# Two context tiles loaded behind the residual input of a fused decoder layer, with new engine orders

## Chip, cores and metric

The kernel runs on all 8 cores of one Trainium2 chip, one batch element on each; the weights are the same for all. The metric is the device time of one execution in microseconds, set by the slowest core; the median of the runs is quoted. The cores exchange nothing.

## The reference

One post-norm decoder layer on x (8 x 112 x 1024) with a context of 375 rows for each batch element, in float32:

```python
x = _layernorm(x + _L0_attn_ref(x, L0_attn_Wq, L0_attn_Wk, L0_attn_Wv, L0_attn_Wo), axis=-1)
x = _layernorm(x + _L0_xattn_ref(x, ctx_4096), axis=-1)
x = _layernorm(x + _L0_ffn_ref(x, L0_ffn_weight, L0_ffn_bias, L0_ffn_lora_A, L0_ffn_lora_B, L0_ffn_lora_start_indices), axis=-1)
```

The attention has 16 heads of 64 features, rotary embedding and a causal mask. The cross attention takes scores x @ key^T with the context as key and value, without projections: softmax over 375 rows, then times the context. The last part is one 1024 x 1024 linear layer with bias plus a low-rank term of rank 16, whose adapter depends on the batch index.

## The kernel before

The weights come as 40 chunks of 512 KB, `w_all[c]`, four for each of ten stages: the two column halves of q and k (q0, k0, q1, k1), v, o and the feed-forward layer (f0, f1). Chunks 0 to 15 are q and k, 16 to 23 v, 24 to 31 the output projection, 32 to 39 the feed-forward layer. A chunk holds 256 input features by 512 columns. Twelve of them fit in a ring of slots: `load_w` waits, from chunk 12 on, until PE has used the chunk that held the slot (`wait_used`, counted by the semaphores `used`).

float32 precision is kept by splitting. ScalarE rounds a raw chunk into `w_hi` (`round_w`, L635), VectorE subtracts to give `w_lo` in the raw chunk's place (`rest_w`, L805). PE then does high(c), weights high by activations high and low (L299), and low(c), weights low by activations high (L311). Ten chunks (`NATIVE`) are multiplied unsplit, in native float32 (L322). The activations are split in the same way. The tiles of the context are `ct` (by token, three tiles of 128 x 1024, 512 KB each) and `cf` (by feature, two halves of 752 KB). `ct` has its row mean taken away: `ctx_mean` sums (L862), `round_ct` and `rest_ct` split (L659, L869). The means also go, turned, into a rank-one correction of the cross scores (`turn_means`, `correct`, L410).

The five engines' programs are written out by hand, one call after another, with semaphores between them; each engine runs its list strictly in order. All loads but the identity go through SyncE's queue. Its order is: x by feature (`x_t`), chunks 0 to 8, ct 0, tables, chunks 9 to 23, ct 1, chunks 24 and 25, ct 2, chunks 26 to 31, cf in two halves, the residual input by token (`x_in_sb`), chunks 32 and 33, the low-rank inputs, chunks 34 to 39.

After the output projection VectorE adds the residual: `add_attention` (z, L880) needs `x_in_sb`. Then `turn_z` transposes, `round_z` and `rest_z` split, `cscore_high` and `cscore_low` multiply with cf (L391), `correct` closes the bank, `cross_top` (L915, L918) takes the maximum, `cross_exp` (L663) the exponential. `keep_warm` (L418) issues matmuls whose result nobody reads while PE waits. `turn_cp` and `mix` (L425, L436) give the context sum, `add_mix` (L934) adds the scaled residual, `turn_z2`, `round_z2` and `rest_z2` split again, and `ffn` (L465), `low_rank` and `add_low` fill three banks (f0, fa, fb). The residual of the last part is put into the weights: `add_residual` (L820) adds an identity block to the raw chunks 32, 33, 38 and 39 before `round_w` may round them. Statistics (`stat_y`, L897), `measure`, GpSimd's power (L1093), `set_back` and `set_y` (L668, L972) end it. For the self-attention, `top`, `exponentials`, `normalise`, `turn_prob`, `keep_prob_t` and `head_out` stand between the weight products.

A product's name in `OPENS` starts a bank and in `CLOSES` ends it; `LAST_CHUNK` says which chunk's use a reader of the bank waits for.

Of the kernel before, what the change touches and what calls it, by code (L numbers as in the profile page):

```python
# [42 lines left out]
KK = 2  # L43
# [12 lines left out]
OPENS = ("hi0", "hi4", "hi8", "hi12", "hi18", "hi20", "hi25", "hi28", "cs0h", "mx0a", "mx1c", "fbhh1",  # L56
          "f0hh0", "fahh1",)
CLOSES = ("hi2", "lo4", "lo10", "lo14", "lo17", "hi23", "hi26", "lo31", "corr", "mx0d", "mx1a", "fblh3",
          "f0lh1", "falh3",)
LAST_CHUNK = (2, 4, 10, 14, 17, 23, 26, 31,)  # L60
# [16 lines left out]
def build(nc, x_tok, x_feat, w_all, ctx_tok, ctx_feat, lora_a, lora_b_bias, starts, route, rotary_causal, identity, out):  # L77
    st = ExitStack()
    with st:
# [17 lines left out]
        def sems(name, count):  # L97
# [73 lines left out]
        x_t_in, x_in, ident_in, tables_in, route_in, a_in, b_in, out_done = [  # L171
            sem(n) for n in ("x_t_in", "x_in", "ident_in", "tables_in", "route_in", "a_in", "b_in", "out_done")]
# [56 lines left out]
        def _(sp):  # L229
# [5 lines left out]

            def load_ct(c):
                sp.dma_start(ct[c][:, :], ctx_tok[c]).then_inc(ct_in[c], 16)
# [24 lines left out]
            load_w(*range(32, 34))  # L262
# [8 lines left out]
        def _(pe):  # L271
# [43 lines left out]
            def native(c):  # L315
# [3 lines left out]
                need(x_t_in, 16)  # L319
# [177 lines left out]
            for _ in range(WARM_UP):  # L497
                pe.matmul(WARM[:, :], warm[:, 0:P], warm[:, :], start=True, stop=True)  # L498
            native(0)
            native(1)  # L500
            native(3)
            native(2)
            high(4)
            high(5)
            low(5)
            native(6)
            high(7)
            low(7)
            low(4)
            high(8)  # L510
            low(8)
            turn_qk(0)
            native(9)
            turn_qk(1)
            high(10)
            mask_scores(0)
            high(11)
            score(0)
            low(11)
            native(12)  # L520
            low(10)
            high(13)
            high(14)
            low(13)
# [638 lines left out]
```

## Time and profile before

| | |
|---|---|
| median of 3 runs | 113.71 us (113.69 to 114.29) |
| profiled execution | 113.46 us |
| span of its slowest core (core 1) | 111.7 us |
| spans of the eight cores | 109.2 to 111.7 us |
| busy, core 1 | PE 95.5, DVE 78.0, ACT 57.1 us |
| bytes moved, core 1 | 26.24 MB, mean 235 GB/s |

The span runs from the first to the last instruction of a core; the 1.76 us between it and the execution's time lie around it. A row of the profile names the line, the engine, the operation, the tile written and the tiles read, the count, and in brackets the idle time of the engine before it with what ended it. PE is TensorE, DVE VectorE, ACT ScalarE, POOL GpSimd, SPq the queue of SyncE. The page's costliest groups of split work:

```profile
L805 DVE TENSOR_TENSOR w_lo<-w_raw,w_hi 128x1024 fp32r<-128x1024 f32 x30 | 35.7, 1221 | 12.1 <-ACT w_hi L635 11.9
L635 ACT ACTIVATE w_hi<-w_raw 128x1024 fp32r<-128x1024 f32 x30 | 31.2, 1057 | 23.7 <-DMA w_raw<-w_all 22.8
...
L862 DVE TENSOR_REDUCE ct_sum<-ct 128x1 f32<-128x1024 f32 x3 | 3.6, 1214 | 1.8 <-DMA ct<-ctx_tok 1.8
```

The last column but one is busy us in total and the mean ns of one; after the second bar stands the idle time before the group and what ended most of it.

### The profile page before, as it was taken

The page shows a single profiled execution, that of the slowest core. Times are in us where ns is not written, and L with a number is a line of the kernel's source. Part 1 is how long each engine was busy: PE and PEld are TensorE (multiplying, and loading weights), DVE is VectorE, ACT ScalarE, POOL GpSimd, SP SyncE. Part 2 cuts the span into 40 slices and gives each one's busy share as a digit, 9 for nine tenths or more (in the row PEclk, how much of TensorE's full clock was granted, in tenths as well). Part 3 has the DMA queues.
Part 4 walks back from the last instruction along what each step waited for, and adds up shares of the span by engine and source line. Part 5 has one row for each costly group of instructions (what it writes and reads, how often), then busy time and mean ns, then how long its engine had stood idle before and what let it go on. Part 6 is the DMA issues. An engine that isn't in the chain of part 4 may idle for free.

```text
span 111.7 us, 1312 instructions; the slowest of 8 cores (109.2 to 111.7 us)
## 1 busy us (share of the span) xinstructions
PE 95.5 (85%) x463; PEld 62.7 (56%) x463; DVE 78.0 (70%) x126; ACT 57.1 (51%) x96; POOL 3.0 (3%) x10
## 2 busy tenths in 40 slices
PE   4948798999999979999919999969979999999600
PEld 2303234555666547776516677738758689886400
DVE  1012007759999596989399995579998899978640
ACT  5030033335637587479945796765088989000030
POOL 1000000000000000000000000000100000410010
PEclk9999999999999999999996799999999999999975
DMA  2979898999999999999999999999994000000014
GB/s 30 235 237 323 273 355 301 313 357 329 304 314 346 352 342 327 327 330 307 318 320 329 315 328 252 232 257 242 324 411 197 6 0 0 0 0 0 0 37 128
DMA packets 7813, 26.24 MB, mean 235 GB/s; under 512 B 1024, under 2 KB 1504, under 8 KB 7808
## 3 DMA queue, kind: packets, MB, share of 16 engines
q1 hardware_dynamic: 7536, 25.88, 74.5%
q10 hardware_dynamic: 272, 0.30, 0.9%
q8 instruction: 3, 0.05, 0.2%
q14 instruction: 2, 0.02, 0.0%
HBM read 25.71 MB, written 0.46 MB: 234 GB/s over the span
## 4 chain that ended last, share of the span: by engine, by line
DMA 47%; PE 15%; DVE 10%; issue 10%; ACT 6%; SPq 5%; POOL 1%; POOLq 1%; ACTq 0%
DMA w_raw<-w_all 31%; DMA ct<-ctx_tok 16%; PE bank L299 8%; DVE w_lo L805 5%; SPq L234 5%; ACT w_hi L635 3%; PE bank L311 2%; DVE ct_sum L862 2%; PE bank L322 2%; POOL ln L1093 1%; PE bank L366 1%; ACT ct_hi L659 1%; ACT y L668 1%; PE bank L348 1%; DVE z L934 1%
## 5 line engine op out<-in xcount | busy, mean ns | idle before, releaser
L805 DVE TENSOR_TENSOR w_lo<-w_raw,w_hi 128x1024 fp32r<-128x1024 f32 x30 | 35.7, 1221 | 12.1 <-ACT w_hi L635 11.9
L635 ACT ACTIVATE w_hi<-w_raw 128x1024 fp32r<-128x1024 f32 x30 | 31.2, 1057 | 23.7 <-DMA w_raw<-w_all 22.8
L322 PE MATMUL bank<-w_raw,x_t 128*112 128x512 f32 x40 | 18.7, 598 | 3.4 <-DMA w_raw<-w_all 3.4
L322 PEld LDWEIGHTS bank<-w_raw,x_t 128*112 128x112 f32 x40 | 6.7, 176 | 11.7 <-issue 8.3
L299 PE MATMUL bank<-w_hi,xz_hi 128*112 128x512 f32 x28 | 12.1, 432 | 0.7 <-ACT w_hi L635 0.7
L299 PE MATMUL bank<-w_hi,xz_lo 128*112 128x512 f32 x28 | 11.0, 394 | 0.0
L311 PE MATMUL bank<-w_lo,xz_hi 128*112 128x512 f32 x28 | 9.6, 435 | 0.2
L668 ACT ACTIVATE y<-bank,ln 112x256 f32<-112x256 f32 x2 | 1.0, 559 | 12.1 <-DVE ln L910 12.1
L299 PEld LDWEIGHTS bank<-w_hi,xz_hi 128*112 128x112 f32 x28 | 4.9, 174 | 3.7 <-ACT w_hi L635 1.8
L299 PE MATMUL bank<-w_hi,hz_hi 128*112 128x512 f32 x16 | 6.9, 432 | 0.0
L299 PE MATMUL bank<-w_hi,hz_lo 128*112 128x512 f32 x16 | 6.8, 424 | 0.0
L498 PE MATMUL bank<-warm 128*128 128x512 f32 x8 | 5.4, 834 | 1.5 <-DVE warm L987 1.5
L311 PEld LDWEIGHTS bank<-w_lo,xz_hi 128*112 128x112 f32 x28 | 4.6, 175 | 3.0 <-DVE w_lo L805 1.1
L805 DVE TENSOR_TENSOR xz_lo<-x_t,xz_hi 128x448 fp32r<-128x448 f32 x2 | 1.2, 622 | 6.6 <-ACT xz_hi L635 6.6
L299 PEld LDWEIGHTS bank<-w_hi,xz_lo 128*112 128x112 f32 x28 | 4.9, 176 | 1.4 <-issue 0.3
L653 ACT ACTIVATE prob<-bank,shift 112x112 f32<-112x112 f32 x16 | 5.4, 356 | 0.0
L1093 POOL TENSOR_TENSOR ln<-ln,minus_half 112x1 f32<-112x1 f32 x3 | 2.6, 855 | 103.4 <-DVE ln L905 103.4
L465 PE MATMUL bank<-w_lo,hz_hi 128*112 128x256 f32 (+1 forms) x24 | 5.3, 331 | 0.0
L465 PE MATMUL bank<-w_hi,hz_hi 128*112 128x256 f32 (+1 forms) x24 | 5.3, 328 | 0.0
L862 DVE TENSOR_REDUCE ct_sum<-ct 128x1 f32<-128x1024 f32 x3 | 3.6, 1214 | 1.8 <-DMA ct<-ctx_tok 1.8
L659 ACT ACTIVATE ct_hi<-ct,ct_back 128x1024 fp32r<-128x1024 f32 x3 | 3.4, 1140 | 2.6 <-DVE ct_back L864 2.6
L465 PE MATMUL bank<-w_hi,hz_lo 128*112 128x256 f32 (+1 forms) x24 | 4.7, 319 | 0.0
(123 smaller groups left out, 152.3 us busy)
## 6 DMA issues: line engine op xcount, KB each, us to landing
w_raw<-w_all SPq DMA_DIRECT2D x40, 512.0 KB, 15.9
ct<-ctx_tok SPq DMA_DIRECT2D x3, 512.0 KB, 16.8
cf_raw<-ctx_feat SPq DMA_DIRECT2D x2, 752.0 KB, 16.9
x_t<-x_feat SPq DMA_DIRECT2D x1, 448.0 KB, 6.1
x_in_sb<-x_tok SPq DMA_DIRECT2D x1, 448.0 KB, 19.7
a_raw<-lora_a SPq DMA_DIRECT2D x1, 256.0 KB, 20.8
b_raw<-lora_b_bias SPq DMA_DIRECT2D x1, 256.0 KB, 21.0
out<-y SPq DMA_DIRECT2D x2, 112.0 KB, 2.1
```

The lines of the kernel that those rows point to most:

```text
L234: sp.dma_start(w_raw[c % RING][:, :, :], w_all[c]).then_inc(w_in[c % RING], 16)
L299: last = pe.matmul(ACC[g][0:S, :], a[:, KK * ck + kk, :], w_hi[c % RING][:, kk, :], start=(name in OPENS and kk == 0 and a is hi), stop=(n ...
L311: last = pe.matmul(ACC[g][0:S, :], hi[:, KK * ck + kk, :], w_lo[c % RING][:, kk, :], start=(name in OPENS and kk == 0), stop=(name in CLOS ...
L322: last = pe.matmul(ACC[g][0:S, :], x_t[:, KK * ck + kk, :], w_raw[c % RING][:, kk, :], start=(name in OPENS and kk == 0), stop=(name in CL ...
L465: last = pe.matmul(FFN[p], a[:, KK * ck + kk, :], w[c % RING][:, kk, cols], start=(name in OPENS and kk == 0), stop=(name in CLOSES and kk ...
L498: pe.matmul(WARM[:, :], warm[:, 0:P], warm[:, :], start=True, stop=True)
L635: return act.activation(to, frm, ACT.Copy)
L653: last = act.activation(prob[:, a, i, :], ATTN[a][0:S, i * S:i * S + S], ACT.Exp, bias=shift[:, a, i:i + 1], accum_out=total[:, a, i:i + 1])
L659: act.activation(ct_hi[c][:, :], ct[c][:, :], ACT.Identity, bias=ct_back[:, c:c + 1]).then_inc(ct_steps[c], 1)
L805: return dve.tensor_tensor(to, a, b.bitcast(F32), ALU.subtract)
L862: dve.tensor_reduce(ct_sum[:, c:c + 1], ct[c][:, :], AX.X, ALU.add).then_inc(ct_steps[c], 1)
L1093: pool.tensor_tensor(ln[i][:, 3:4], ln[i][:, 2:3], minus_half[:, :], ALU.pow).then_inc(ln_steps[i], 1)
```

## The change

Loads: `x_t` comes in two halves of four feature tiles each, the second behind chunk 1, each with a semaphore of its own. All three ct tiles leave the weight stream: ct 0 stands between the halves of cf, ct 1 and ct 2 behind `x_in_sb`, ahead of chunk 32. Tables come after chunk 7.

Moved between engines: `ctx_mean` from VectorE (reduction and multiplication) to ScalarE (a copy in place with accumulated sum, and a scaled copy). `normalise` is split: VectorE takes the reciprocals (`invert`), the scaling of group 0 is done by ScalarE in four activations, that of groups 1, 2 and 3 still by VectorE in one operation. `keep_qk` of q0 and k1 goes to ScalarE. `keep_v(0)`, `keep_prob_t(0)` and `(1)`, and `round_heads(0)` go to VectorE. ScalarE's two activations that write y are one of 512 columns.

Orders: every engine's list is permuted. On PE, the first product is chunk 1, low(8) stands behind low(13), native(18) behind low(22), turn_means behind cscore_low(0), all three `keep_warm` ahead of `turn_cp`, and the 36 feed-forward products, the low-rank ones and the closing ones are in a new order. `keep_warm` names two more semaphores. On VectorE, `add_residual(33)` stands ahead of `rest_ct(1)` and `cross_top`. The count of matmuls is unchanged.

```diff
 NATIVE = (0, 1, 2, 3, 6, 9, 12, 15, 18, 21,)
-LAST_CHUNK = (2, 4, 10, 14, 17, 23, 26, 31,)
+LAST_CHUNK = (2, 7, 8, 14, 18, 20, 26, 29,)
...
+            def load_x(n):
+                sp.dma_start(x_t[:, fours(n), :], x_feat[:, fours(n), :]).then_inc(x_t_in[n], 16)
+
...
-            sp.dma_start(x_t[:, :, :], x_feat).then_inc(x_t_in, 16)
-            load_w(*range(0, 9))
+            load_x(0)
+            load_w(*range(0, 2))
+            load_x(1)
+            load_w(*range(2, 8))
+            sp.dma_start(tables[:, :, :], rotary_causal).then_inc(tables_in, 16)
+            load_w(*range(8, 32))
+            load_cf(0)
             load_ct(0)
-            sp.dma_start(tables[:, :, :], rotary_causal).then_inc(tables_in, 16)
-            load_w(*range(9, 24))
-            load_ct(1)
-            load_w(*range(24, 26))
-            load_ct(2)
-            load_w(*range(26, 32))
-            load_cf(0)
             load_cf(1)
             sp.dma_start(x_in_sb[:, :], x_tok).then_inc(x_in, 16)
+            load_ct(1)
+            load_ct(2)
             load_w(*range(32, 34))
             load_low()
             load_w(*range(34, 40))
...
             def keep_warm():
                 need(z_steps[1], Z_SET)
+                need(z_steps[0], Z_ROUNDED)
+                need(cf_steps[0], CF_ROUNDED)
...
-            def set_y(q):
+            def set_y():
                 act.wait_ge(ln_steps[2], BACK_SET)
-                act.activation(y[:, quarter(q)], QUARTER[q], ACT.Identity, bias=ln[2][:, 4:5],
-                               scale=ln[2][:, 3:4]).then_inc(y_set[q], 1)
+                act.activation(y[:, half(0)], FFN["f0"], ACT.Identity, bias=ln[2][:, 4:5],
+                               scale=ln[2][:, 3:4]).then_inc(y_set[0], 1)
...
+            def ctx_mean(c):
+                act.wait_ge(ct_in[c], 16)
+                act.activation(ct[c][:, :], ct[c][:, :], ACT.Copy, accum_out=ct_sum[:, c:c + 1]).then_inc(ct_steps[c], 1)
+                act.wait_ge(ct_steps[c], CT_SUMMED)
+                act.activation(ct_back[:, c:c + 1], ct_sum[:, c:c + 1], ACT.Copy, scale=-1.0 / D).then_inc(ct_steps[c], 1)
+
+            def normalise(a):
+                act.wait_ge(prob_steps[a], INVERTED)
+                for i in range(GROUP):
+                    last = act.activation(prob[:, a, i, :], prob[:, a, i, :], ACT.Copy, scale=inv[:, a, i:i + 1])
+                last.then_inc(prob_steps[a], 1)
+
...
+            round_cf(0)
+            ctx_mean(0)
+            round_cf(1)
+            round_ct(0)
+            round_z(0)
+            ctx_mean(1)
+            ctx_mean(2)
+            round_z(1)
+            round_ct(1)
             keep_means()
...
+            rest_ct(0)
+            measure(0)
             rest_z(1)
-            measure(0)
+            add_residual(33)
+            rest_ct(1)
+            set_back(0)
+            cross_top()
+            rest_low(0)
+            rest_ct(2)
+            add_residual(32)
             choose()
...
```

The products' order on PE around chunk 8, and at the end of the last stage, after the change (one call to a line in the code, here run together):

```
native(12) high(11) mask_scores(0) high(10) score(0) low(10) high(13) low(11) low(13) low(8) native(15)
...
ffn("f0","lh",1) ffn("fb","lh",3) ffn("fa","hh",3) ffn("fa","lh",3) ffn("fa","lh",2) ffn("fb","hh",1) ffn("fb","lh",2)
```

VectorE from cross_top on, after the change:

```
cross_top() rest_low(0) rest_ct(2) add_residual(32) choose() rest_cp(1) rest_cp(0) cross_invert() rest_w(35) add_mix(0)
rest_w(32) stat(1,0) add_mix(1) rest_z2(0) stat(1,1) rest_w(36) rest_z2(1) measure(1) add_residual(38) add_residual(39)
keep_deviation() rest_w(37) rest_low(1) rest_w(34) keep_low() rest_w(39) rest_w(33) rest_w(38) stat_y(0) ...
```

## Rows read from the trace of the kernel before

**Rows 1.** The list of cores: span from first to last instruction, mean granted TensorE clock.

```profile
core 1: 111.7 us, clock 0.965
```

**Rows 2.** The page's 40 slices of 2.79 us: busy tenths of DVE and DMA.

```profile
DVE  1012007759999596989399995579998899978640
...
DMA  2979898999999999999999999999994000000014
```

**Rows 3.** Timeline, DVE, core 1: start us, us, line, operation, [idle before <-releaser].

```profile
73.30 0.69 DVE L880 TENSOR_TENSOR z<-bank,x_in_sb 112x512 f32<-112x512 f32 x1 [1.96 <-DMA x_in_sb<-x_tok]
...
79.10 0.15 DVE L939 CAST starts_f<-starts_i 64x4 f32<-64x4 int32 x1
...
79.89 1.27 DVE L869 SCALAR_TENSOR_TENSOR ct_lo<-ct,ct_back,ct_hi 128x1024 fp32r<-128x1024 f32 x1
81.33 0.55 DVE L915 TENSOR_REDUCE ctop<-bank 112x1 f32<-112x375 f32 x1 [0.18 <-PE bank L410]
81.91 0.16 DVE L918 TENSOR_TENSOR cshift<-ctop,ln 112x1 f32<-112x1 f32 x1
...
85.74 0.49 DVE L820 TENSOR_TENSOR w_raw<-w_raw,ident 128x128 f32<-128x128 f32 x2
87.00 0.75 DVE L934 SCALAR_TENSOR_TENSOR z<-bank,cfactor,x 112x512 f32<-112x512 f32 x1 [0.77 <-PE bank L436]
...
92.69 3.49 DVE L805 TENSOR_TENSOR w_lo<-w_raw,w_hi 128x1024 fp32r<-128x1024 f32 x3
...
104.95 0.76 DVE L897 BATCH_NORM_STATS2 y_stats<-bank 112x6 f32<-112x256 f32 x2 [0.31 <-PE bank L465]
```

**Rows 4.** The same timeline for ACT, core 1.

```profile
81.30 1.06 ACT L635 ACTIVATE w_hi<-w_raw 128x1024 fp32r<-128x1024 f32 x1 [1.22 <-DMA w_raw<-w_all]
...
82.78 0.64 ACT L663 ACTIVATE cprob<-bank,cshift,ln 112x375 f32<-112x375 f32 x1
...
87.02 0.80 ACT L706 ACTIVATE x<-z,ln 112x512 f32<-112x512 f32 x1
...
107.12 1.02 ACT L668 ACTIVATE y<-bank,ln 112x256 f32<-112x256 f32 x2 [12.07 <-DVE ln L910]
```

**Rows 5.** Timelines of core 6: a row of DVE, then one of ACT.

```profile
72.25 0.69 DVE L880 TENSOR_TENSOR z<-bank,x_in_sb 112x512 f32<-112x512 f32 x1 [1.36 <-DMA x_in_sb<-x_tok]
...
105.35 1.02 ACT L668 ACTIVATE y<-bank,ln 112x256 f32<-112x256 f32 x2 [12.06 <-DVE ln L910]
```

**Rows 6.** The same two rows of core 7.

```profile
72.30 0.69 DVE L880 TENSOR_TENSOR z<-bank,x_in_sb 112x512 f32<-112x512 f32 x1 [2.18 <-DMA x_in_sb<-x_tok]
...
106.78 1.02 ACT L668 ACTIVATE y<-bank,ln 112x256 f32<-112x256 f32 x2 [12.07 <-DVE ln L910]
```

**Rows 7.** Stretches: core 1's 60 to 67 us, then core 7's 72 to 78 us.

```profile
core 1: us, PE busy (x) PEld busy (x) DVE busy (x) ACT busy (x) POOL busy (x), PEclk, DMA share, GB/s
60.00:67.00 7.00, 7.00 (x38) 5.06 (x37) 6.86 (x7) 6.21 (x9) 0.00 (x0) 0.79 1.01 324
...
72.00:78.00 6.00, 4.70 (x20) 4.12 (x21) 5.05 (x8) 2.57 (x4) 0.00 (x0) 0.72 1.04 307
```

**Rows 8.** Timeline of SyncE's queue, core 1: weight chunks 32 and 33.

```profile
54.38 1.09 SPq L234 DMA_DIRECT2D w_raw<-w_all  x2
```

**Rows 9.** DMA issues of core 1 in 55.2:55.6 and 49.6:50.0; last number: us to landing.

```profile
w_raw<-w_all SPq DMA_DIRECT2D x1, 512.0 KB, 23.0
...
w_raw<-w_all SPq DMA_DIRECT2D x1, 512.0 KB, 10.6
```

**Rows 10.** Timeline of PE, core 1, columns as in rows 3.

```profile
8.84 3.66 PE L322 MATMUL bank<-w_raw,x_t 128*112 128x512 f32 x8 [1.98 <-DMA w_raw<-w_all]
...
58.16 0.60 PE L356 MATMUL bank<-ident,prob 112*112 112x112 f32 x4 [2.29 <-DVE prob L852]
...
67.16 1.54 PE L311 MATMUL bank<-w_lo,hz_hi 128*112 128x512 f32 x6
68.54 0.39 PE L299 MATMUL bank<-w_hi,hz_hi 128*112 128x512 f32 x1
...
89.35 1.16 PE L465 MATMUL bank<-w_hi,hz_hi 128*112 128x256 f32 x6
```

More of the change, by code:

```diff
@@ L529, in _ @@
-            turn_prob(0)
-            turn_qk(3)
-            turn_prob(1)
-            high(19)
-            mask_scores(1)
-            low(16)
-            score(1)
-            high(20)
-            low(20)
-            high(17)
-            high(16)
-            low(19)
-            low(17)
+            high(14)
+            high(16)
+            low(16)
+            high(17)
+            turn_qk(3)
+            low(17)
+            turn_qk(2)
+            turn_prob(1)
+            native(21)
@@ L542, in _ @@
+            mask_scores(1)
+            low(19)
+            score(1)
+            turn_prob(0)
+            high(19)
+            low(22)
+            native(18)
             high(22)
             low(23)
-            native(21)
             head_out(0)
-            turn_prob(2)
-            low(22)
-            turn_prob(3)
-            high(23)
-            turn_means()
-            high(25)
+            high(20)
+            high(23)
+            turn_prob(3)
+            low(20)
+            high(25)
@@ L569, in _ @@
+            low(27)
+            high(26)
+            high(31)
+            high(27)
+            low(26)
+            high(30)
+            low(31)
+            turn_z(0)
+            low(30)
+            high(29)
             cscore_high(0)
@@ L571, in _ @@
             cscore_low(0)
+            turn_means()
             cscore_high(1)
@@ L595, in _ @@
-            ffn("fa", "hl", 0)
-            ffn("f0", "hh", 1)
-            ffn("fa", "hh", 0)
-            ffn("fa", "lh", 0)
-            ffn("fa", "hh", 3)
-            ffn("fa", "hl", 1)
-            ffn("fb", "hh", 3)
+            turn_z2(0)
+            mix(1, "b")
+            ffn("f0", "hh", 1)
+            ffn("f0", "lh", 0)
+            ffn("f0", "hh", 0)
+            turn_z2(1)
+            ffn("f0", "hl", 0)
+            ffn("fa", "hl", 0)
+            ffn("fb", "hl", 1)
+            ffn("fa", "hl", 1)
@@ new lines, in _ @@
+            ffn("f0", "lh", 3)
+            ffn("fb", "lh", 0)
+            ffn("fb", "hh", 0)
+            ffn("fa", "lh", 0)
+            ffn("f0", "hl", 1)
+            low_rank()
+            ffn("f0", "hh", 2)
+            ffn("fa", "hh", 0)
+            add_deviation()
+            ffn("fa", "hl", 2)
+            ffn("f0", "hl", 2)
+            ffn("fb", "hh", 3)
+            ffn("fb", "hl", 2)
+            ffn("f0", "hh", 3)
+            ffn("fa", "hh", 1)
+            ffn("fa", "hh", 2)
@@ L985, in keep_qk, with keep_v, keep_prob_t, round_heads @@
                 copy(kept[g][:, :, :], pair_halves(ACC[g])[:, :, 1, :]).then_inc(qk_steps[g], 1)
+            def keep_v(n):
+                wait_acc(dve, STAGES.index("v0") + n)
+                copy(v_sb[:, half(n)], ACC[STAGES.index("v0") + n][0:S, :]).then_inc(v_kept[n], 1)
+            def keep_prob_t(a):
+                dve.wait_ge(prob_steps[a], PROB_TURNED)
+                copy(prob_t[:, a, :, :], four(ATTN[a], S)).then_inc(prob_steps[a], 1)
+            def round_heads(r):
+                dve.wait_ge(heads_steps[r], HEADS_DONE)
+                copy(hz_hi[:, fours(r), :], four(HEAD_OUT[r])).then_inc(heads_steps[r], 1)
+            def normalise(a):
+                dve.wait_ge(prob_steps[a], INVERTED)
+                dve.tensor_tensor(prob[:, a, :, :], prob[:, a, :, :],
+                                  inv[:, a, :].unsqueeze(2).broadcast_to([S, GROUP, S]),
+                                  ALU.mult).then_inc(prob_steps[a], 1)
             dve.memset(warm[:, :], 1.0).then_inc(warm_set, 1)
```

286 lines of the change are left out of this document (119 added, 167 removed).

## The prediction

> **What bounds the kernel now.** I read the list of cores first: core 1 is the slowest, 111.7 us [rows 1]; its times are used below unless another core is named. The page's slices then show the DMA engines at eight tenths or more from 8 us and at nine from 20 us on, until 84 us [rows 2]: the loads are one saturated stream, with SyncE's issue order as its order. The question is which tile of that stream is waited for last. The DVE timeline answers it: z starts at 73.30 after 1.96 us of waiting for x_in_sb [rows 3], that is, the attention output was ready 1.96 us before the residual input landed. From there to the last activation is 107.12 - 73.30 = 33.8 us [rows 3, 4]. The same two rows on core 6 give 105.35 - 72.25 = 33.1 us [rows 5], on core 7 106.78 - 72.30 = 34.5 us [rows 6], again after DMA waits of 1.36 and 2.18 us. The other five cores lie between. So the end is the landing of x_in_sb plus a chain of 33 to 34.5 us, and what PE does before 70 us has slack. Core 7's extra 1 us has a likely cause: between 72 and 78 us it was granted a mean clock of 0.72 [rows 7], some 3.4 us at 1.2 instead of 2.4 GHz.
>
> **Context loads behind x_in_sb.** Before, all three ct tiles (512 KB each) stand ahead of x_in_sb in the stream; the second and third now come behind it, the first stays ahead. At 324 GB/s [rows 7] 0.524 MB takes 1.62 us, so x_in_sb lands 2 x 1.62 = 3.24 us earlier, at 73.30 - 3.24 = 70.06. All weights up to chunk 31 land earlier too, by up to 4.9 us (three tiles). w33 has the same bytes ahead of it as before: it is the second of the pair that begins at 54.38 [rows 8], so issued at about 54.95, and took 23.0 us to land [rows 9]: 77.95, unchanged. Everything behind it is unchanged too.
>
> Is z ready at 70.06? Before, it was ready at 73.30 - 1.96 = 71.34. Ahead of it core 1's PE lost 2.29 us at 58.16 to DVE, which was queued behind the mean of the third ct tile [rows 10], and then ran at a mean clock of 0.79 from 60 to 67 us [rows 7], about 1.5 us more. Without both it is ready near 67.6. From both sides: if neither goes away, 71.3 (the gain is then 2.0, not 3.2), if both, 67.6; the new order moves ct out of that queue altogether, so I take 67.6 plus about 1 us for new waits at head_out(1), and x_in_sb stays last.
>
> **w33 comes last instead.** DVE now runs add_residual(33) behind rest_z(1) and ahead of rest_ct(1) and cross_top. It waits for w33 until 77.95. Queued behind it: rest_ct(1), set_back(0), cross_top, and with cross_top the softmax of the cross attention on ScalarE, and all of PE's mixing. With durations of [rows 3]: the residual pair 0.45, rest_ct 1.20 (1.27 less overlap), set_back 0.08, cross_top with cshift 0.74 (81.33 to 82.07): exp can start at 77.95 + 2.47 = 80.42. Before it started at 82.78 [rows 4]: 2.36 us earlier.
> Does the score side finish before that? ScalarE now holds the sums of ct, so round_z(1) stands behind the third tile's sum, and that tile lands at 70.06 + 3.24 = 73.30. A sum there costs no row of the trace; bounds: 1.06 us (a 1024-wide activation, [rows 4]) below, DVE's reduction 1.22 + 0.15 plus an accumulator read 0.2 above. Near the latter: 1.45 us. round_z(1) then ends at 75.3; eight score matmuls of 0.17, the low ones and the correction bring PE to 78.1. The column of waits is thus w33's by 1.5 us (cross_top can start only at 79.65). Beside it, a_raw lands about 1 us after w33 and its rounding ends near 79.6: also covered.
> The Trainium skill (ScalarE: Activation LUTs, Rules for kernel authors) says that adds and multiplies belong on VectorE, which would speak against moving sums and the prob scaling; for these fp32 tiles the two engines' rows are 1.06 and 1.22 us, so the trace does not bear the rule out here. By it the sums would be dearer on ScalarE; at twice the price PE would come near 80.9, and the gain would fall by 1.3 us.
>
> **From exp to the feed-forward stage.** DVE is full from here. Behind cross_top (80.3): rest_low(0) 0.60 (half of a 1024-wide subtraction), rest_ct(2) 1.20, add_residual(32) 0.40, choose 0.79 (79.10 to 79.89), rest_cp 0.48 (224 and 112 columns), cross_invert 0.10, rest_w(35) 1.16 (a third of 3.49) [rows 3] = 4.73, so add_mix(0) starts at 85.0 against 87.00 before: 2.0 earlier. w35 is in time: w34 had landed by 81.30 [rows 4], one more chunk is 1.6 us, its rounding 1.06, 84.0, against DVE's arrival at 83.9. Between add_mix(0) and the first ffn matmul lay 89.35 - 87.00 = 2.35 us [rows 3, 10]; now turn_z2(0) stands behind mix(1,a) and only mix(1,b) after it, 2.2. The stage starts at 87.2, 2.1 us earlier.
> **The feed-forward stage.** Its matmuls are the same ones in another order, 17.8 us from the first to the activation of y (107.12 - 89.35), and PE ended at 104.9 (DVE's statistics wait for it until 104.95, [rows 3]), so at 102.8 now. DVE's steps from add_mix(0) on sum to 15.9 us: seven rests of 1.17 (8.2), b 1.15, two z2 halves with statistics and rests 3.7, two residual pairs 0.8, small steps with the wait for GpSimd's power 2.0. The last, w38, is done near 101.0. PE wants it in its last three products of two matmuls each, 0.7 us before its end, at 102.1. Covered, by about 1.1 us: the narrowest cover of the sum. If it is gone, each us costs a us.
> **Output.** One 512-wide activation (0.80 for x1, [rows 4]) in place of two 256-wide ones (1.02): 0.22 less, all of it on the path.
>
> **What costs nothing.** x in halves: the first matmul now wants chunk 1, behind 224 KB of x and two chunks; 8.84 + 1.62 - 0.7 = 9.8 instead of 8.84 [rows 10]. PE is ahead of the stream there and waits again at the next landings, and z has slack; hidden. keep_qk(0), (3) and normalise(0) on ScalarE, keep_v(0), keep_prob_t(0), (1) and round_heads(0) on DVE: each 0.4 to 0.6 us on engines that idle before 55 us. DVE loses three sums of 1.37 us there.
>
> **Sum.** 2.1 + 0.2 = 2.3 us. The profiled execution is 113.46 us with a span of 111.7; it would be 111.2. The median of the runs, 113.71, gives 111.4.
>
> **Rivals.**
> (A) As above, w33's landing in place of x_in_sb's: 111.4, between 110.7 and 112.2 by the narrow covers. Chance 0.50.
> (B) x_in_sb alone decides, because w33 lands sooner (a smoother stream, no stretch at 240 to 250 GB/s): the full 3.24 + 0.2, so 110.3. Against it: the bytes ahead of w33 are the same. 0.14.
> (C) The clock. PE may now wait up to 3 us for x_in_sb where core 1's waited about 1; core 7's clock fell around such a wait [rows 6, 7], core 1's after 2.29 us [rows 7, 10]. If that meets the ffn stage or exceeds w33's 1.5 us cover, about 1 us goes: 112.5. The Trainium skill (TensorE: Matmul & The Clock Gate, Why this matters for your kernels) also warns of idle gaps between bursts of matmuls, and [rows 7] agree. 0.16.
> (D) The tail does not move: the stream's last chunks land at the same times as before, and DVE's queue behind them, full to the end, decides; or normalisation is held up by a new order. 113.5. For it: DVE is at seven tenths or more in the slices after 84 us [rows 2]. Against: DVE starts that queue 2 us earlier. 0.11.
> (E) Slower: the ring runs dry. Twelve slots; chunk 20 may be issued only when both products of chunk 8 are done, and low(8) has moved from ahead of turn_qk(0) to behind low(13). Work from chunk 12's landing (28.9 to 29.1): 4 native of 0.457, sixteen f32r products of 0.23 (6 in 1.38) [rows 10], mask and scores 1.4 and three more products: 37 us. In flight then: chunks 17 to 19, until 40.8. So chunk 20 is issued 3.8 us ahead of need; before, the shortest such lead was 10.6 us from issue to landing [rows 9], so the row does not say how little is enough. The price: every us of bubble delays x_in_sb, w33 and all behind them by a us; it outweighs the gain when low(8) comes over 4 us later than worked out (a bubble of over 2.9 us): 114.6 or more. The Trainium skill (DMA: Bandwidth & Descriptors, Anatomy of one DMA) puts the fixed part of one DMA at about 2 us; by that estimate the lead is enough. 0.09.
>
> **How the numbers follow.** The forecast is A's 111.4. A measurement of this kernel can tell about 0.5% from no change, that is outside 113.14 to 114.28. Faster: A, B and C, 0.80. Same: most of D, 0.10. Slower: E and the rest of D, 0.10. The range leaves out D and E: 110.0 (B, with 0.3 for unknown prices) to 113.2 (C with DVE's cover gone).
>
> **What would show it.** z's first row waits for x_in_sb and starts near 70. DVE's residual pair of w33 waits for a DMA until about 78, and cross_top follows 1.7 us later; exp near 80.4; first ffn matmul near 87.2; y near 105. A DMA slice under nine tenths between 35 and 60 us would be E. Low clock behind 70 us on most cores would be C. If exp starts at 79.5 or earlier, B. If ffn starts early and y does not, D. I am wrong at the root if z no longer waits for x_in_sb.

## The result, and the profile after

The changed kernel took 117.66 us (median of four executions, 117.51 to 117.91) against 114.0 for the kernel before in the same session (113.69 to 117.54): a ratio of 1.0313, 95% interval 1.0196 to 1.0429. A ratio, here and below, is taken over the executions close to each kernel's fastest, so it need not be the quotient of the medians beside it. The forecast was 111.4 (110.0 to 113.2), so it missed its range, on the wrong side. The profiled execution took 117.59 us, with a span of 115.8.

The number can't be read without one view, the list of cores (span, mean granted TensorE clock):

```profile
core 1: 107.3 us, clock 0.977
core 2: 115.8 us, clock 0.830
core 3: 114.4 us, clock 0.829
core 4: 109.1 us, clock 0.966
core 5: 109.4 us, clock 0.977
core 6: 115.4 us, clock 0.826
core 7: 115.0 us, clock 0.829
```

These are two results in one: cores 0, 1, 4 and 5 ran at 107.3 to 109.4 us (before: 109.2 to 111.7 over all eight cores), cores 2, 3, 6 and 7 at 114.4 to 115.8 with a granted clock near 0.83. In the other three executions, too, four or six cores stood there, always in pairs (0 and 1, 2 and 3, and so on) and in two of them with all four cores of one die (0 to 3, 4 to 7), and of the four of before one came to 117.54 us. The comparisons further down therefore say which of the two they are of. The page of core 2 (busy us and share; slices of 2.9 us; chain that ended last):

```profile
span 115.8 us, 1318 instructions; the slowest of 8 cores (107.3 to 115.8 us)
...
PE 103.6 (90%) x463; PEld 71.4 (62%) x463; DVE 74.0 (64%) x121; ACT 60.2 (52%) x106; POOL 2.1 (2%) x10
...
PEclk9999988888888888888888888888888888888885
DMA  2999999999999169999999999999995000000005
...
PE 52%; DMA 19%; issue 14%; DVE 4%; ACT 3%; SPq 3%; POOLq 1%; POOL 0%; DVEq 0%
```

PE is busy 103.6 us instead of 95.5, and makes up 52% of the chain. The clock goes down at 15 us and stays down. What was the bound before, the landing of x_in_sb, is not waited for here: z comes after a wait for PE (so on three of the four cores near 0.83; on core 6 z still waited 2.96 us for x_in_sb, until 73.92). Core 2's DVE and ACT timelines (start, duration, line, operation, [idle before <-releaser]):

```profile
73.72 0.69 DVE L891 TENSOR_TENSOR z<-bank,x_in_sb 112x512 f32<-112x512 f32 x1 [1.98 <-PE bank L315]
...
111.67 0.78 ACT L674 ACTIVATE y<-bank,ln 112x512 f32<-112x512 f32 x1 [11.79 <-DVE ln L921]
```

And the same on core 1, whose clock was 0.977:

```profile
69.31 0.69 DVE L891 TENSOR_TENSOR z<-bank,x_in_sb 112x512 f32<-112x512 f32 x1 [2.94 <-DMA x_in_sb<-x_tok]
...
75.45 0.61 DVE L827 TENSOR_TENSOR xz_lo<-bank,xz_hi 128x448 fp32r<-128x448 f32 x1
75.98 0.48 DVE L842 TENSOR_TENSOR w_raw<-w_raw,ident 128x128 f32<-128x128 f32 x2
76.38 1.28 DVE L880 SCALAR_TENSOR_TENSOR ct_lo<-ct,ct_back,ct_hi 128x1024 fp32r<-128x1024 f32 x1
77.58 0.15 DVE L921 SCALAR_TENSOR_TENSOR ln<-ln 112x1 f32<-112x1 f32 x1
77.90 0.55 DVE L926 TENSOR_REDUCE ctop<-bank 112x1 f32<-112x375 f32 x1 [0.17 <-PE bank L414]
...
78.68 0.67 ACT L669 ACTIVATE cprob<-bank,cshift,ln 112x375 f32<-112x375 f32 x1 [0.53 <-DVE cshift L929]
...
103.01 0.78 ACT L674 ACTIVATE y<-bank,ln 112x512 f32<-112x512 f32 x1 [10.09 <-DVE ln L921]
```

From z to the last activation core 2 takes 37.95 us and core 1 33.70. Of the 8.66 us between their ends 4.41 lie ahead of z and 4.25 behind it.

Against core 1 of before ([rows 3, 4]): z 73.30 to 69.31, exp 82.78 to 78.68, y 107.12 to 103.01. From z to exp 9.37 us (was 9.48), from exp to y 24.33 (was 24.34). The gain of this core is thus the earlier z. But 9.48 was not what the kernel before needs at full clock: on its cores 0, 4, 5 and 6 z to exp took 8.78 to 8.93 us. PE's timelines show where most of the 0.6 us went, first core 6 of before, then core 1 after the change:

```profile
72.99 0.60 PE L328 MATMUL bank<-ident,z 112*128 112x112 f32 x4 [1.11 <-DVE z L880]
...
74.32 0.40 PE L391 MATMUL bank<-cf_hi,xz_hi 128*112 128x376 f32 x1 [0.26 <-ACT xz_hi L635]
```

```profile
70.05 0.60 PE L332 MATMUL bank<-ident,z 112*128 112x112 f32 x4 [2.01 <-DVE z L891]
...
71.89 0.33 PE L395 MATMUL bank<-cf_hi,xz_hi 128*112 128x376 f32 x1
```

From turn_z to the first scores it was 1.33 us and is 1.84: in the new order high(29), four products, stands between them.

The pair of w33 (L842) starts at 75.98 **without any wait**: w33 was there, and cross_top waits for PE. Core 1's queue after the change, the issue of the second of these chunks (at 57.1) with its time to landing, and the stream between x_in_sb and w33, after and then before:

```profile
56.70 0.88 SPq L235 DMA_DIRECT2D w_raw<-w_all  x2
...
w_raw<-w_all SPq DMA_DIRECT2D x1, 512.0 KB, 18.6
...
69.30:75.70 6.40, 5.65 (x36) 5.13 (x36) 6.36 (x10) 5.69 (x11) 0.01 (x1) 1.00 1.04 321
...
73.30:78.00 4.70, 3.72 (x23) 3.02 (x22) 4.70 (x8) 2.61 (x4) 0.00 (x0) 1.00 1.06 239
```

So w33 landed at 75.7, not at 77.95, and step A of the forecast is refuted on this core.

### The profile page after: what moved, and what is told of

Same layout as the page of the kernel before. It is cut to its first block, busy times and chain, and to the rows that moved or that the text cites. A ratio compares the mean times of both kernels' runs of the same rounds, so it can differ in the third digit from the quotient of the medians.

```text
span 115.8 us, 1318 instructions; the slowest of 8 cores (107.3 to 115.8 us)
## 1 busy us (share of the span) xinstructions
PE 103.6 (90%) x463; PEld 71.4 (62%) x463; DVE 74.0 (64%) x121; ACT 60.2 (52%) x106; POOL 2.1 (2%) x10
## 4 chain that ended last, share of the span: by engine, by line
PE 52%; DMA 19%; issue 14%; DVE 4%; ACT 3%; SPq 3%; POOLq 1%; POOL 0%; DVEq 0%
DMA w_raw<-w_all 19%; PE bank L303 18%; PE bank L315 8%; PE bank L326 7%; PE bank L442 4%; PE bank L395 4%; SPq L235 2%; PE bank L424 2%; PE bank L332 2%; PE bank L370 2%; ACT w_hi L641 2%; PE bank L360 1%; PE bank L352 1%; DVE w_lo L827 1%; DVE hz_lo L827 1%
## 5 line engine op out<-in xcount | busy, mean ns | idle before, releaser
L326 PE MATMUL bank<-w_raw,x_t 128*112 128x512 f32 x40 | 21.8, 682 | 3.8 <-DMA w_raw<-w_all 3.8
L303 PE MATMUL bank<-w_hi,xz_hi 128*112 128x512 f32 x28 | 13.8, 495 | 0.2 <-ACT w_hi L641 0.2
L303 PE MATMUL bank<-w_hi,xz_lo 128*112 128x512 f32 x28 | 12.1, 433 | 0.0
L315 PE MATMUL bank<-w_lo,xz_hi 128*112 128x512 f32 x28 | 10.5, 477 | 0.0
L315 PEld LDWEIGHTS bank<-w_lo,xz_hi 128*112 128x112 f32 x28 | 5.4, 204 | 2.4 <-issue 1.3
L674 ACT ACTIVATE y<-bank,ln 112x512 f32<-112x512 f32 x1 | 0.8, 777 | 11.8 <-DVE ln L921 11.8
L471 PE MATMUL bank<-w_hi,hz_lo 128*112 128x256 f32 (+1 forms) x24 | 6.0, 362 | 0.0
L641 ACT ACTIVATE xz_hi<-x_t 128x448 fp32r<-128x448 f32 x2 | 1.1, 569 | 8.3 <-DMA x_t<-x_feat 8.3
L315 PE MATMUL bank<-w_lo,hz_hi 128*112 128x512 f32 x16 | 5.2, 443 | 0.0
L471 PEld LDWEIGHTS bank<-w_hi,hz_hi 128*112 128x112 f32 x24 | 4.3, 202 | 0.6
## 6 DMA issues: line engine op xcount, KB each, us to landing
cf_raw<-ctx_feat SPq DMA_DIRECT2D x2, 752.0 KB, 11.4
```

Of the source, the lines that this page charges most:

```text
L303: last = pe.matmul(ACC[g][0:S, :], a[:, KK * ck + kk, :], w_hi[c % RING][:, kk, :], start=(name in OPENS and kk == 0 and a is hi), stop=(n ...
L315: last = pe.matmul(ACC[g][0:S, :], hi[:, KK * ck + kk, :], w_lo[c % RING][:, kk, :], start=(name in OPENS and kk == 0), stop=(name in CLOS ...
L326: last = pe.matmul(ACC[g][0:S, :], x_t[:, KK * ck + kk, :], w_raw[c % RING][:, kk, :], start=(name in OPENS and kk == 0), stop=(name in CL ...
L471: last = pe.matmul(FFN[p], a[:, KK * ck + kk, :], w[c % RING][:, kk, cols], start=(name in OPENS and kk == 0), stop=(name in CLOSES and kk ...
L641: return act.activation(to, frm, ACT.Copy)
```

## The experiments

The theories: **full clock**, z is set by x_in_sb and the rest follows at a fixed distance; **E**, the ring of twelve slots runs dry behind chunk 19 and gives back a part; **C**, PE's wait for z lets the clock fall; **A**, w33 sets exp; **S**, the new start (x in halves) brings on the low clock of whole executions. "Undisturbed" are executions in which no core had a mean clock under 0.92; their median is of the slowest core's time (five more of before, with a pair at 0.89 to 0.90, are in neither column). A ratio is to the kernel before beside it on the same chip. The rows pool four later sessions on three chips, in which the kernel before stood at 113.03, 113.81, 112.62 and 113.39 us undisturbed, so differences of under 1 us between rows of different sessions are not safe.

| kernel | executions | with cores near 0.82 | undisturbed, us | full-clock cores, median span |
|---|---|---|---|---|
| before (all later sessions) | 86 | 5 | 113.09 | 109.7 |
| changed (first measurement and four more) | 48 | 10 | 112.42 | 107.9 |
| changed, old start | 30 | 0 | 112.42 | 107.9 |
| before, new start | 12 | 0 | 113.5 | 109.95 |
| changed, low(8) early | 6 | 0 | 110.63 | 106.65 |
| the same, ct ahead of x_in_sb | 6 | 3 | 115.05 | 111.7 |
| before, loads moved only | 12 | 0 | 113.77 | 110.65 |
| changed, low(8) early, filled wait | 13 | 3 | 109.18 | 106.3 |
| the same, old start | 12 | 1 | 109.39 | 106.0 |
| the same as filled, w33 late | 7 | 1 | 109.05 | 106.35 |

### The changed kernel again, and the start

The kernel itself, with no edit:

> The changed kernel once more, unaltered. In its profile four cores had a mean granted clock of 0.83 and spans of 114 to 116 us, the other four 0.97 to 0.98 and 107 to 109 us, where the kernel before had 109 to 112 us on all eight. Theory K (the clock, brought by the change): again some cores near 0.83 in every round, the slowest core at 115 to 116 us, time 117 to 118 us, while the kernel before beside it keeps 0.97 on all cores and stays near 113.7. Theory L (the clock is drawn at random for each execution, whatever the kernel): the kernel before shows 0.83 as often as this one, and where neither does, this one is faster by 2 us, near 111.5. Under both, a core at full clock has a span of 107 to 110 us.

Measured 112.59 us against 113.04, ratio 0.9824 (0.975 to 0.9898); one of twelve executions had low cores. So in another session **the same kernel is not slower but a little faster**: by 1.8% by the ratio, which rests on two of its twelve executions, by 0.4% by the medians. It was taken again beside the later kernels:

> The changed kernel a third time, to see whether the clock near 0.83 belongs to it. So far it met it in 4 of 4 executions of the first measurement (the kernel before beside it: 1 of 4) and in 1 of 12 of the second (the kernel before: 1 of 29). Theory K' (the change makes it likelier): it shows again more often than in the kernel before. Theory L (it belongs to the chip and the moment): as often in the one as in the other. Where no core is near 0.83 both theories give 112 to 112.6 us against 113.0.

> The changed kernel a fourth time, as the measure for the three beside it. So far some cores were at a granted clock near 0.83 in 9 of its 24 executions and in 5 of 50 of the kernel before. Theory K': some 4 in 10 again, the kernel before 1 in 10. Theory L: no difference. Without such cores 112 to 112.5 us.

> The changed kernel a fifth time. Counts so far of executions with some cores near a granted clock of 0.83: kernels with the changed kernel's order and its new start 16 of 61, those with its order and the old start 0 of 24, the kernel before 8 of 67. Theory S': 1 in 4 again. Theory L: no more than the kernel before beside it.

114.59 with four of eight executions low (0.9883, 0.9792 to 0.9974, over the others), 112.09 with one of twelve (0.9832, 0.9763 to 0.9901), 112.35 with none of twelve (0.9922, 0.9808 to 1.0037). The start undone in the changed kernel, and alone in the kernel before:

```diff
-OPENS = ("hi1", ...
+OPENS = ("hi0", ...
-            load_x(0)
-            load_w(*range(0, 2))
-            load_x(1)
-            load_w(*range(2, 8))
+            sp.dma_start(x_t[:, :, :], x_feat).then_inc(x_t_in[0], 16)
+            load_w(*range(0, 9))
...
-            native(1)
             native(0)
+            native(1)
```

> The changed kernel with the start of the kernel before: x by feature in one load ahead of chunk 0, tables after chunk 8, chunk 0 multiplied first, x rounded in one go. Theory S (the first 16 us set the clock: PE starts 1 us later and then runs sixteen native matmuls without a gap, and the clock falls at 15 us): the clock comes back, no core under 0.95, time 111.5. Theory M (the whole pattern of PE's work, or chance, sets it): as the changed kernel, 117 to 118 us with cores near 0.83. Full-clock cores are at 107 to 110 us either way, since z waits for the residual input at 69 to 71 us.

> The changed kernel with the old start (a2_start) once more: it met the low clock in 0 of 12 executions, the changed kernel on the same chip in 5 of 20. Theory S' (the start makes the low clock likelier): again none or one in 10. If it meets it as often as the changed kernel beside it, the start has no part in it. Without such cores 111.5 to 112.3 us.

> The changed kernel with the old start a third time. Theory S': none or at most one execution with cores near 0.83. Theory L: as often as in e1_after. Without such cores 111.6 to 112.3 us.

> The kernel before with the start of the changed one alone: x by feature in halves, the second behind chunk 1, chunk 1 multiplied first. Theory S: the clock falls to 0.81 at 15 us on some cores and the time rises to about 117. Theory M: no effect, 113.7 within 0.3, the first 1 us of PE being hidden behind the stream of loads.

Undone: 112.09 us, 0.9858 (0.9808 to 0.9909); again 111.92, 0.9841 (0.976 to 0.9923), and 112.77, 0.9961 (0.9805 to 1.0117). Alone: 113.5 us, 1.0036 (0.9995 to 1.0078). The start brings nothing and costs at most 0.8% (the end of the last interval), and no execution of these was low. As a plain cause S falls: the new start was never low in the kernel before (0 of 12) nor in the last repetition (0 of 12), and kernels with the old start do meet the low clock (5 of 86 of before, one of the best version below). As a matter of frequency it stays open. In the later sessions kernels with the new start were low in 13 of 88 executions, those with the old one in 6 of 140, which is more than chance gives; but 9 of the 13 fell in one session, where kernels with the old start had 3 of 29 and none had the changed orders. Outside it, kernels with the changed orders were low in 4 of 56 executions with the new start and in 1 of 42 with the old, which is within chance, as is the changed kernel alone, 6 of 44 against 5 of 86. So neither the start nor the new orders are cleared of making the low clock likelier. Why the first measurement had 4 of 4 is not settled either.

### low(8) back in its place

```diff
-CLOSES = ("hi2", "hi7", "lo8", ...
+CLOSES = ("hi2", "hi7", "lo11", ...
-LAST_CHUNK = (2, 7, 8, ...
+LAST_CHUNK = (2, 7, 11, ...
             high(8)
+            low(8)
             turn_qk(1)
...
             low(13)
-            low(8)
             native(15)
```

> The changed kernel with low(8) back right behind high(8), so that chunk 20 can be issued some 10 us sooner. In the changed kernel DMA falls to a tenth of its rate in the slice at 36 to 39 us. Ring theory: the gap closes, z starts 1.0 to 2.5 us earlier on every core (68 to 69 us on those at full clock) and their spans fall to 106 to 107 us; on cores near 0.83 PE is the bound and the span stays at 114 to 116. Rival: the gap is made up for later (the stream has slack), z stays at 69 to 71.

Measured 110.63 us, ratio 0.9771 (0.9706 to 0.9836); undisturbed it is 1.8 us under the changed kernel (1.9 in the same session, 112.52), and 2.4 under the kernel before (113.03): the gain that was forecast. The changed kernel's core 3 from 26 to 46 us, in slices of 0.5 us (DMA's busy tenths, GB/s):

```profile
DMA  9999999989999989998996642045989999797949
GB/s 352 344 311 311 377 270 369 377 320 361 369 410 377 352 320 361 360 344 238 303 295 246 270 197 90 33 66 106 303 328 418 393 336 295 221 270 254 295 147 328
```

and PE's timeline on that core:

```profile
35.31 1.56 PE L315 MATMUL bank<-w_lo,xz_hi 128*112 128x512 f32 x6
```

The six matmuls end the lows of chunks 13 and 8 near 36.8; only then may chunk 20 be issued (the queue's timeline has it at 36.91), and the stream is at zero to four tenths from 38 to 39.5. The stretch 35 to 48 us on cores 3 and 5, the two latest at z, of the changed kernel (busy us by engine, granted clock, DMA share, GB/s):

```profile
35.00:48.00 13.00, 12.69 (x67) 8.32 (x65) 9.65 (x17) 7.98 (x23) 0.00 (x0) 1.00 0.84 253
...
35.00:48.00 13.00, 12.71 (x67) 8.30 (x65) 9.82 (x17) 8.21 (x24) 0.00 (x0) 1.00 0.82 247
```

and with low(8) early:

```profile
35.00:48.00 13.00, 12.96 (x71) 8.71 (x70) 11.57 (x20) 9.79 (x21) 0.00 (x0) 1.00 1.00 326
...
35.00:48.00 13.00, 12.86 (x70) 8.71 (x70) 11.68 (x20) 9.67 (x22) 0.00 (x0) 1.00 1.01 329
```

The gap is 13 x 0.16 to 13 x 0.18 = 2.1 to 2.3 us of the stream; on the other six cores the share was 0.91 to 0.99. z starts on the eight cores at 66.92 to 71.15 in the changed kernel and at 66.91 to 68.63 here. So E was there at a price of about 2 us on the slowest cores: too little to turn the sign, enough to eat most of the gain. At the low clock it is larger, as PE reaches low(8) later; core 2 of the first profile, 36 to 42 us:

```profile
36.00:42.00 6.00, 6.00 (x20) 3.83 (x20) 4.44 (x8) 3.35 (x10) 0.00 (x0) 0.81 0.35 124
```

that is 6 x 0.65 = 3.9 us.

### The context tiles ahead of x_in_sb

On top of low(8) early:

```diff
             load_cf(1)
-            sp.dma_start(x_in_sb[:, :], x_tok).then_inc(x_in, 16)
             load_ct(1)
             load_ct(2)
+            sp.dma_start(x_in_sb[:, :], x_tok).then_inc(x_in, 16)
```

> The changed kernel with low(8) early (a3_low8) and with one thing undone: ct 1 and ct 2 are loaded ahead of the residual input instead of behind it. Main theory (the residual input's landing sets the end, 24.3 us from exp and 33.7 us from z to y): z moves from 68 us to 71.2 us, the span and the time grow by 3.2 us each, 110.6 to 113.8. Rival (chunk 33 or DVE's queue sets it): under 1 us.

Measured 117.17 us, ratio 1.013 (1.0027 to 1.0233); three of the six executions were low, undisturbed it is 115.05, 4.4 us above the kernel that it was made from (3.6 if each is set against the kernel before in its own session). Core 0, DVE's and ACT's timelines, then the stretches 66 to 72 and 72 to 80 us:

```profile
71.33 0.69 DVE L891 TENSOR_TENSOR z<-bank,x_in_sb 112x512 f32<-112x512 f32 x1 [6.81 <-DMA x_in_sb<-x_tok]
...
83.22 0.67 ACT L669 ACTIVATE cprob<-bank,cshift,ln 112x375 f32<-112x375 f32 x1 [0.46 <-DVE cshift L929]
...
107.55 0.78 ACT L674 ACTIVATE y<-bank,ln 112x512 f32<-112x512 f32 x1 [10.10 <-DVE ln L921]
```

```profile
66.00:72.00 6.00, 0.20 (x1) 0.00 (x0) 0.67 (x2) 1.73 (x2) 0.00 (x0) 0.91 1.03 272
72.00:80.00 8.00, 7.92 (x34) 6.95 (x35) 6.49 (x12) 4.54 (x10) 0.56 (x1) 0.64 1.04 301
```

z starts at 70.52 to 72.61 on the eight cores, median 71.4, against 66.91 to 68.63, median 68.15, with the tiles behind: 3.25 us, the 3.24 of two tiles as the forecast had them. That they agree to the hundredth is luck: between two profiles of one kernel the median z differs by up to 1.1 us (66.97 and 68.06 for the best version). The rest is the clock: PE worked 0.20 us between 66 and 72, was granted 0.64 from 72 to 80, and z to exp is 11.89 us instead of 9.37 (10.91 to 12.04 on the eight cores). The main step is shown by this from its other side.

### Filling PE's wait

Twelve matmuls that nobody reads go between low(31) and turn_z(0), on top of low(8) early:

```diff
+            def fill(count):
+                need(cf_steps[0], CF_ROUNDED)
+                need(prob_steps[3], PROB_KEPT)
+                for i in range(count):
+                    pe.matmul(bank[7][0:S, 0:LKE], hz_hi[:, i % KT, :], cf_hi[:, i % GROUP, :], start=True, stop=True)
...
             low(31)
+            fill(12)
             turn_z(0)
```

> The changed kernel with low(8) early and with twelve matmuls of 376 columns, 2 us in all, whose result nobody reads, put into PE's wait for z ahead of turn_z(0). In a3_low8 three of eight cores (1, 4 and partly others) had a granted clock of 0.78 to 0.9 after that wait, and z to exp took 10.85 us there against 9.37. Clock theory: z to exp is 9.4 us on all eight cores, the slowest core gains up to 1.5 us, the median of the time 0.5 to 1.2, to 109.5 to 110.1. Rival: the clock falls all the same, or the added matmuls delay turn_z(0): no change or up to 0.5 us slower.

> The changed kernel with low(8) early and the filling matmuls, new start, again. Theory S': 1 in 4 with cores near 0.83. Without such cores 109.2 us.

Measured 109.29 us, ratio 0.9625 (0.9561 to 0.969), and 109.2, 0.9728 (0.9618 to 0.9838). Without the filling, two of the eight cores (1 and 4) lost clock behind z. Core 1, stretches 66 to 72 and 72 to 80 us:

```profile
66.00:72.00 6.00, 3.60 (x17) 2.55 (x16) 3.03 (x4) 4.45 (x7) 0.00 (x0) 0.90 1.02 345
72.00:80.00 8.00, 8.00 (x42) 6.82 (x41) 6.79 (x15) 5.34 (x10) 0.55 (x1) 0.86 1.04 319
```

With it, core 4:

```profile
66.00:72.00 6.00, 5.58 (x33) 4.80 (x32) 3.82 (x5) 4.90 (x7) 0.00 (x0) 1.00 1.03 360
72.00:80.00 8.00, 7.84 (x46) 6.34 (x45) 7.72 (x18) 6.73 (x15) 0.55 (x1) 1.00 1.02 314
```

On the two cores z to exp was 10.87 and 10.84 us, on the other six 9.37 to 9.39; with the filling the clock stays at full height there on all eight, z to exp is 9.36 to 9.43 on five, and 9.65, 10.02 and 10.42 on cores whose x_in_sb came early. There the filling itself is in the way: on core 1 turn_z(0) starts at 68.58, behind the twelve matmuls and 1.85 us after z instead of 0.75. So C was true on single cores, at 1.5 us each, and since the slowest core counts, the whole kernel paid: 110.63 to 109.2 is 1.4 us, across sessions; against the kernel before beside each it is 2.1 to 2.2.

The kernel before pays it too. On its cores 2, 3 and 7 z to exp took 9.85 to 10.31 us instead of 8.8, with a granted clock of 0.79 from 72 to 80 us. Core 2:

```profile
72.00:80.00 8.00, 6.53 (x30) 5.65 (x31) 6.39 (x14) 3.39 (x5) 0.39 (x1) 0.79 1.03 271
```

The dips came behind PE waits of 2.33, 3.04 and 3.54 us. With the new start alone four cores of eight had one. That makes 7 of 16 cores in the order of before, and 17 of 66 in the changed orders without the filling (the kernel with ct ahead of x_in_sb aside). The filling was not tried in the kernel before, so how much of its gain belongs to the new orders is not shown.

### Is it w33?

add_residual(33) behind rest_low(0) instead of ahead of rest_ct(1) and cross_top, on top of the filled kernel:

```diff
             rest_z(1)
-            add_residual(33)
             rest_ct(1)
...
             rest_low(0)
+            add_residual(33)
             rest_ct(2)
```

> The changed kernel with low(8) early and the filling, and with add_residual(33) moved from ahead of rest_ct(1) and cross_top to behind rest_low(0). The prediction had DVE wait there for chunk 33 until 78 us. In the profiles it does not wait; theory: chunk 33 lands about 76 us or sooner, the step has at most its own 0.45 us on the path, so exp comes 0 to 0.45 us earlier and the time is 108.8 to 109.2. The prediction's step: with the wait gone, exp comes 1.5 us earlier, 107.7.

Measured 109.15 us, 0.9706 (0.9651 to 0.9761), against 109.2 of the filled kernel: no change. Core 0's DVE timeline:

```profile
67.90 0.69 DVE L898 TENSOR_TENSOR z<-bank,x_in_sb 112x512 f32<-112x512 f32 x1 [2.65 <-DMA x_in_sb<-x_tok]
...
76.61 0.55 DVE L933 TENSOR_REDUCE ctop<-bank 112x1 f32<-112x375 f32 x1 [0.58 <-PE bank L414]
```

cross_top waits 0.58 us for PE instead of 0.17: the pair was cover, PE is the bound of this stretch. Behind exp, where DVE is full, the pair is not free: exp to y is 24.72 to 24.74 us on all eight cores instead of 24.33, 0.4 us that the median of the time doesn't show. Only three rows in all the profiles have the pair wait for its chunk, for 0.15, 0.32 and 0.47 us. The one of 0.32 us is of the changed kernel (w33 at 77.44, z at 70.37), the shortest of the best version, core 3:

```profile
74.08 0.50 DVE L847 TENSOR_TENSOR w_raw<-w_raw,ident 128x128 f32<-128x128 f32 x2 [0.15 <-DMA w_raw<-w_all]
```

There w33 landed at 74.08, 3.9 us ahead of the 77.95 that the forecast took over; on the eight cores of the kernel with low(8) early it landed at 73.4 to 74.9.

### The loads alone

The kernel before with its loads in the new order (x in one piece), the ct sums still on DVE; calls are moved only where the new order of loads would block them:

```diff
-            load_ct(0)
...
-            load_w(*range(9, 24))
-            load_ct(1)
-            load_w(*range(24, 26))
-            load_ct(2)
-            load_w(*range(26, 32))
+            load_w(*range(9, 32))
             load_cf(0)
+            load_ct(0)
             load_cf(1)
             sp.dma_start(x_in_sb[:, :], x_tok).then_inc(x_in, 16)
+            load_ct(1)
+            load_ct(2)
...
             add_attention(1)
+            ctx_mean(1)
             stat(0, 0)
             stat(0, 1)
+            ctx_mean(2)
             rest_z(1)
```

> The kernel before with the loads of ct moved as in the change, the rest as it was: products in the old order, sums of ct still on DVE (behind rest_cf and z, since the tiles come later), rounding of chunks 32 and 34 behind exp. low(8) and native(18) are early here, so the ring can't run dry. If the loads alone carry the gain: z at 68 to 69 us, span 106.5 to 107.5, time 110.5 to 111.5. If ScalarE's taking over the sums matters: DVE's three sums of 1.37 us between z and exp lengthen that stretch from 9.4 to 11 or 12 us, time 112 to 113.

Measured 113.77 us, 1.0013 (0.9964 to 1.0062): nothing, although z starts at 66.5 to 68.3 on the eight cores. Core 0, PE's timeline and then DVE's:

```profile
71.50 0.33 PE L389 MATMUL bank<-cf_hi,xz_hi 128*112 128x376 f32 x1
...
75.66 0.27 PE L372 MATMUL bank<-ident,ct_back 128*1 128x128 f32 x1 [2.23 <-DVE ct_back L862]
...
76.12 0.52 PE L389 MATMUL bank<-cf_lo,xz_hi 128*112 128x376 f32 x1
...
74.21 1.20 DVE L860 TENSOR_REDUCE ct_sum<-ct 128x1 f32<-128x1024 f32 x1
...
80.55 0.55 DVE L913 TENSOR_REDUCE ctop<-bank 112x1 f32<-112x375 f32 x1 [2.91 <-PE bank L408]
```

The sums now lie on DVE between z and exp; PE waits 2.23 us for the third, then runs slower (0.52 us for a matmul that took 0.33 before the wait; the granted clock of 72 to 80 us is 0.79), and z to exp takes 11.4 to 13.0 us on the eight cores. Exp to y takes 26.2 instead of 24.34, which was not foreseen: rest_ct(1) and the pair of chunk 32 now stand behind exp on DVE as well. So moving the sums to ScalarE is no side issue: with them on DVE PE waits, and what the loads win at z is lost behind it. How much the sums alone are worth is not shown, as no run moves only them.

### The best version

Filled wait, low(8) early and the old start together:

> All three edits together: the changed kernel with low(8) early, the twelve filling matmuls and the old start. 109.0 to 109.4 us where no core is near 0.83, slowest span 107.2 to 107.6, better than both kernels. Theory S': no execution near 0.83; otherwise about a third at 118.7, since PE is the bound there and the filling is paid in full.

> The same with the old start, again: 109.0 us. Theory S': no execution with cores near 0.83; theory L: as many as in e3_fill.

Measured 109.03 us, 0.969 (0.9633 to 0.9748), and 109.69, 0.9782 (0.9663 to 0.9902). Old or new start makes no difference that these executions show. Both versions beat the kernel before (113.09) by 3.7 us or more and the changed one (112.42) by 3 us in undisturbed executions. With cores near 0.82 they don't: five such executions of this part took 118.6 to 119.3 us, against 115.6 to 117.3 for the kernel before. There PE is the bound, and 2 us of filling are on its path.

## Why the prediction was wrong, step by step

**What bounds the kernel** was read rightly for cores at full clock, and for them alone: "what PE does before 70 us has slack". At 0.81 PE is 103.6 us busy, the slack is gone, z waits for PE on three cores of four, and the order of the loads buys nothing: cores near 0.82 had a median span of 113.9 us in the kernel before and of 114.9 in the changed one. This case is the step that is missing, and it makes the measured 117.66: without such cores the same kernel takes 112.42, inside the forecast's range. Why the low clock came in all four executions of the first measurement stays open. Rival C was a dip behind a wait, at 112.5, not a lower clock from 15 us to the end. The Trainium skill (TensorE: Matmul & The Clock Gate, Part 1: The HAM clock gate) describes a clock of 13/16, 0.8125, that takes a whole die once three of its cores run dense matmuls: the value is that of the rows, the extent mostly is not (a whole die in two of the first four executions, otherwise two cores of a die at a time, and in most executions none).

**Undisturbed**, the change brings 113.09 to 112.42 us, 0.7 of the 2.3 forecast (0.5 to 1.9 in the four sessions), though the typical core gains 1.8 (109.7 to 107.9). By steps:
- x_in_sb 3.24 us earlier: right in mechanism and size, 3.25 us when the tiles are put back; with the ring mended the typical core gains 3.05 (109.7 to 106.65), close to 3.24 and the output's 0.24 less the 0.6 us by which z to exp grew. "x_in_sb stays last" held.
- w33 at 77.95, "unchanged": wrong. The forecast took equal bytes for equal time, and 23.0 us from one core's trace; w33 landed at 75.7 on core 1, as the stream ran at 321 GB/s behind x_in_sb where it had run at 239, and next to nobody waited for it. So B's mechanism held (x_in_sb alone decides), with E's loss on top.
- z to exp by PE: forecast 8.05 us to the last correction, 8.6 measured to ctop (69.31 to 77.90). It is this chain, thought to lie under w33's by 1.5 us, that decides; high(29) ahead of the first scores was not in its sum. A ct sum on ScalarE took 1.28 to 1.44 us with what belongs to it (71.13 to 72.41, 72.41 to 73.85), forecast 1.45.
- The feed-forward stage and its narrow cover: held, 24.31 to 24.40 us from exp to y on every core of the changed kernel at full clock, against 24.15 to 24.78 before; 27.05 to 27.06 on those near 0.82.
- Output: 0.22 forecast, 0.24 measured (1.02 to 0.78).
- x in halves: nothing, as forecast.
- Rival E: the issue time was right (37 forecast, 36.8 measured). The step that failed is "in flight then: chunks 17 to 19, until 40.8": the stream fell off from 36 us on and was all but over by 38.5, so the lead was 1.7 us, not 3.8, and the new chunk's bytes came at 39.5, 2.6 us after the issue at 36.91. The Trainium skill's fixed part of about 2 us (DMA: Bandwidth & Descriptors, Anatomy of one DMA) did not serve as a measure of the lead: the page gives it for loads issued by GpSimd and puts most of it behind the last byte, while the 2.6 us here lie ahead of the first ones. Price 1.8 to 1.9 us; the forecast had E only as a case large enough to turn the sign.
- Rival C: true on single cores, 1.5 us. The forecast weighed it as one case for all cores; where the slowest of eight counts, a mishap on one core in four is in most executions. But it is no loss against before: the forecast had PE's wait as new ("where core 1's waited about 1"), while other cores of before waited up to 3.54 us and dipped as well.

So E alone is the missing gain: with low(8) early the kernel is 2.4 us under the kernel before, where 2.3 was forecast. That this sum fits is partly luck. It was worked out along w33, which nobody waited for, and the chain that decides gained more at z and lost some of it again before exp.

## What to carry to other kernels

A load that is waited for last is worth moving, but only with all that hangs on the loads it is exchanged with: here the sums had to leave VectorE, and PE's order around the ring had to keep every slot free in time. Look at the release of each ring slot beside the last landing in flight, not beside a mean rate. With eight cores count the slowest: a clock dip on single cores behind a wait is a cost of the kernel, and a filled wait takes it away, if the filling ends before the wait does. (With low(8) early, PE waits of 2.02 and 2.40 us brought a dip on cores 4 and 1, and one of 2.86 on core 3 did not, so the length alone doesn't tell.) And before a forecast ask how the kernel stands at the lower clock, since a change that trades PE's slack for DMA time is worth nothing there.

## What the runs showed of the hardware

- Whole executions with pairs of cores (0 and 1, 2 and 3, 4 and 5, 6 and 7) at a granted clock of 0.81 from about 15 us to the end, most others at full clock beside them: in the later sessions 5 of 86 executions of the kernel before, on two of the three chips, and 14 of the 142 of all other kernels.
- The stretch z to exp shows the clock in steps: 9.37 us on a core at full clock, 10.84 to 10.87 on cores whose clock fell in it, 11.89 on one whose x_in_sb was waited for 6.81 us.
- The sums of 128x1024 fitted on ScalarE among its other work (1.05 us each and 0.19 for the accumulator), and PE waited for none of them between z and exp on core 1; on VectorE the same sums took 1.20 us each and PE waited 2.23 us for the third.
